# Hybrid windowed and causal attention with a mixture of experts on eight cores: four input transfers, high products of two tiles ahead, other engine orders

### What does this kernel compute?

```python
x = x + conv_ref(gn(x), ...)            # x: (32, 16, 16, 256); gn over 32 groups of 8 channels in each image
t = tokens(x)
t = t + attn_ref(ln(t), w_qkv, w_out)   # causal attention, 16 heads of 16
t = t + ffn_ref(ln(t), gate_w, ...)     # 8 experts, the best 2 of each token

def conv_ref(x, Wq, Wk, Wv, bv, Wo, bo, logit_scale, cpb_w1, cpb_b1, cpb_w2):
    # windows of 8 x 8, shifted by 4; 16 heads of 16
    q, k, v = xw @ Wq.T, xw @ Wk.T, xw @ Wv.T + bv
    qn, kn = q / max(norm(q), 1e-12), k / max(norm(k), 1e-12)
    logits = einsum('bhnd,bhmd->bhnm', qn, kn) * exp(min(logit_scale, LOG100))
    logits = logits + 16.0 * sigmoid(bias)   # bias: relu(table @ cpb_w1.T + cpb_b1) @ cpb_w2.T, looked up by position
    return roll_back((softmax(where(mask, -inf, logits)) @ v) @ Wo.T + bo)
```

### What does the change do?

- The first pair's input comes in four transfers of 128 KB (one for each channel half and image) in place of two of 256 KB, two issued by ScalarE and two by SyncE, and VectorE's statistics go through them in the order in which they are issued.
- The second half of the first weights (chunk 1) is issued by ScalarE behind its input transfers instead of by SyncE.
- ScalarE's high parts of the input are two phases, G2b (first image) and G2c (second image), so that the copies of the v weights (P2) stand between them.
- The high by high products of the first two tiles (G3a.0, G3b.0) come first, and all their products with a low part follow in a new phase, G3e.0.
- The orders of TensorE, ScalarE and VectorE are others throughout, and the fills stand in other places: 60 of them instead of 70, of which 8 stand ahead of G2a.1 and G3c.0, where there were none.

Of each engine's order the first three lines are shown.

```diff
@@ -71,32 +71,32 @@
 
 ORDER = {engine: [(name, int(pair)) for name, pair in (item.split(".") for item in order.split())] for engine, order in {
     "tensor": """
-        G2a.0 G2b.0 G3a.0 G3b.0 G2a.1 G2b.1 T1.0 G3c.0 G3d.0 T2.0 G3a.1 G3b.1 G3c.1 G3d.1 T3.0 G4k.0 T6.0 G4q.0 M0.0 M1.0 Mr0.0
-        G4q.1 Ws1.0 M2.0 G4k.1 M0.1 M3.0 M1.1 Ws0.0 Mr0.1 Wv1.0 Mr1.0 M2.1 Wv0.0 Ws2.0 Ws3.0 B.0 M3.1 Ws0.1 Mr1.1 Wv2.0 Wv3.0 Ws3.1
-        Wt0.0 Wt1.0 Wt2.0 Wt3.0 Ws2.1 WOt0.0 Ws1.1 WOt1.0 WOp0.0 WOp1.0 Wv3.1 Wv2.1 Wv1.1 Wv0.1 Wt3.1 Wt2.1 Wt1.1 Wt0.1 L1t0.0
...
+        G2a.0 G2b.0 G3a.0 G3b.0 G3e.0 G2a.1 T1.0 G2b.1 T2.0 G3c.0 G3d.0 G3a.1 G3b.1 G3c.1 T3.0 G3d.1 G4q.0 T6.0 G4k.0 M0.0 M1.0
+        Mr0.0 G4q.1 Ws1.0 M2.0 G4k.1 Ws0.0 M0.1 M3.0 M1.1 Wv0.0 Mr1.0 M2.1 Ws2.0 Mr0.1 B.0 Wv1.0 Ws3.0 Ws0.1 M3.1 Wv3.0 Wt0.0 Mr1.1
+        Wt1.0 Ws3.1 Wv2.0 WOt0.0 Ws2.1 Wt3.0 Wt2.0 WOp0.0 WOt1.0 Ws1.1 Wv3.1 WOp1.0 Wv0.1 Wv1.1 Wv2.1 Wt1.1 Wt0.1 Wt3.1 Wt2.1 WOt0.1
...
         X5.1 X6.1 E2s.1 X7.1
     """,
     "scalar": """
-        G2b.0 P2.0 G3a.0 G3b.0 G2b.1 G3c.0 G3d.0 T2.0 G3a.1 G3n.0 G3b.1 T2x.0 G3c.1 G3d.1 G4k.0 G4q.0 G3n.1 G4o.0 Mr0.0 P4.0 G4q.1
-        Ws1.0 G4k.1 P3.0 Ws0.0 Wv1.0 Mr1.0 Mr0.1 Wv0.0 Ws2.0 Ws3.0 P6.0 G4o.1 Ws0.1 Mr1.1 Wv2.0 Wv3.0 Ws3.1 Ws2.1 WOt0.0 WOt1.0
-        Ws1.1 Wv3.1 Wv2.1 Wv1.1 L1n.0 Wv0.1 L1y.0 WOt1.1 L1t1.0 WOt0.1 L1t0.0 L1n.1 L2q.0 L1y.1 L1t0.1 L1t1.1 L2k.0 L2q.1 L2k.1
...
+        G2b.0 P2.0 G2c.0 G3a.0 G3b.0 T2.0 G2b.1 G2c.1 G3c.0 G3d.0 G3a.1 G3n.0 T2x.0 G3b.1 G3c.1 G3d.1 G4q.0 G4k.0 G3n.1 Mr0.0 P3.0
+        G4o.0 G4q.1 Ws1.0 G4k.1 Ws0.0 P4.0 G4o.1 Wv0.0 Mr1.0 Ws2.0 Mr0.1 P6.0 Wv1.0 Ws3.0 Ws0.1 Wv3.0 Mr1.1 Ws3.1 Wv2.0 WOt0.0 Ws2.1
+        WOt1.0 Ws1.1 Wv3.1 Wv0.1 Wv1.1 L1n.0 Wv2.1 L1y.0 WOt0.1 L1t0.0 WOt1.1 L1t1.0 L1n.1 L2q.0 L1y.1 L1t0.1 L1t1.1 L2k.0 L2q.1
...
     """,
     "vector": """
-        G1.0 G2a.0 G2b.0 P1h.0 P1.0 G3x0.0 P2.0 G1.1 G2a.1 G3x1.0 G2b.1 G3a.0 T1.0 G3x0.1 G3x1.1 G3b.0 G3c.0 G3d.0 G3n.0 T2.0 G3m.0
-        G3a.1 T3.0 G3b.1 G3c.1 G3d.1 T5.0 G4b.0 G3n.1 M0.0 M1.0 G3m.1 G4b.1 M2.0 Ws1.0 M0.1 M3.0 M1.1 Ws0.0 M2.1 Ws2.0 Ws3.0 B.0
-        M3.1 R.0 R.1 Ws0.1 Wt0.0 Wt2.0 Wt3.0 Wt1.0 Ws3.1 WOt0.0 Ws2.1 WOt1.0 Ws1.1 WOp0.0 WOp1.0 L1n.0 Wt3.1 Wt2.1 Wt0.1 Wt1.1
...
+        G1.0 G2a.0 G2b.0 P1h.0 P1.0 G3x0.0 P2.0 G1.1 G2a.1 T1.0 G3x1.0 G3a.0 G2b.1 G3b.0 G3x0.1 G3x1.1 T2.0 G3c.0 G3d.0 G3n.0 G3a.1
+        G3m.0 G3b.1 T3.0 G3c.1 G3d.1 G3n.1 G4b.0 T5.0 M0.0 M1.0 G3m.1 M2.0 G4b.1 Ws1.0 Ws0.0 M0.1 M3.0 M1.1 M2.1 Ws2.0 B.0 R.0 R.1
+        Ws3.0 M3.1 Wt0.0 Ws0.1 Wt1.0 Ws3.1 WOt0.0 Wt3.0 Wt2.0 Ws2.1 WOp0.0 WOt1.0 Ws1.1 WOp1.0 L1n.0 Wt0.1 Wt1.1 Wt3.1 Wt2.1 WOt0.1
...
     """,
     "gpsimd": """
         P3a.0 P3b.0 P4a.0 P4b.0 P4c.0 P4d.0 P5a.0 P5b.0 P5c.0 P5d.0 P5e.0 P5f.0 P5g.0 P5h.0 P6.0
@@ -108,7 +108,7 @@
 
 
 
-FILL = {("M0", 0): 7, ("M1", 0): 2, ("Mr0", 0): 7, ("G4q", 1): 5, ("Ws1", 0): 2, ("M0", 1): 5, ("M1", 1): 2, ("Ws1", 1): 1, ("Wt2", 1): 3, ("Wt1", 1): 1, ("WOt0", 1): 1, ("L2q", 0): 1, ("L2k", 0): 1, ("LM1a", 0): 6, ("LM2a", 0): 2, ("LM2a", 1): 5, ("LM1r", 0): 5, ("LM1b", 1): 6, ("S12", 0): 1, ("LT2", 0): 2, ("LT1", 1): 1, ("S23", 1): 2, ("LT2", 1): 2}
+FILL = {("G2a", 1): 2, ("G3c", 0): 6, ("G3b", 1): 1, ("T6", 0): 2, ("M0", 0): 4, ("Mr0", 0): 9, ("Ws1", 0): 2, ("M0", 1): 4, ("M3", 0): 3, ("Wv0", 0): 2, ("Mr1", 0): 2, ("Ws0", 1): 3, ("Wt2", 1): 1, ("L1t1", 0): 1, ("L2q", 0): 2, ("L1t0", 1): 3, ("LM1a", 0): 4, ("LM2c", 0): 1, ("S12", 0): 1, ("LM1b", 1): 2, ("V10", 0): 2, ("LM2r", 0): 2, ("LOt2", 1): 1}
 
 SPOT = {}
 
@@ -132,7 +132,7 @@
          "E2t": (1,), "E2s": (2,), "X0": (2,), "X1": (2,), "X2": (2,), "X3": (2,), "X4": (2,), "X5": (2,), "X6": (2,), "X7": (2,)}
 SIZES["B"] = (1,)
 
-FILLED_BY = {"V10": "V11", "V12": "V13", "V20": "V21", "V22": "V23"}
+FILLED_BY = {(f"V{blk}{m}", p): f"V{blk}{m + 1}" for blk in (1, 2) for m in (0, 2) for p in range(PAIRS)} | {("G3a", 0): "G3e", ("G3b", 0): "G3e"}
 BANKS = 8
 
 
@@ -153,7 +153,7 @@
             given[phase, p, k] = (b, begun[b], before)
             begun[b] += 1
             for m in range(b, b + size):
-                holder[m], until[m] = (phase, p, k), place[FILLED_BY.get(phase, phase), p]
+                holder[m], until[m] = (phase, p, k), place[FILLED_BY.get((phase, p), phase), p]
     return given
 
 
@@ -173,7 +173,7 @@
 PER = {
 
     "gn_mean": dict(G1=4), "gn_dev": dict(G2a=1), "gn_seed": dict(G2b=1), "gn_scale": dict(G2b=1),
-    "gn_norm": dict(G2b=4), "gn_y": dict(G3x0=2, G3x1=2), "xparts": dict(G3x0=1, G3x1=1),
+    "gn_norm": dict(G2b=2, G2c=2), "gn_y": dict(G3x0=2, G3x1=2), "xparts": dict(G3x0=1, G3x1=1),
 
 
     "qk_red": dict(G3a=1, G3b=1, G3c=1, G3d=1), "qk_ss": dict(G3n=1),
@@ -330,7 +330,7 @@
         S = {name: sem(name) for name in PER}
         identb_loaded, ident_loaded, avg_loaded, cpb_loaded, consts_loaded, later_loaded = (
             sem("identb_loaded"), sem("ident_loaded"), sem("avg_loaded"), sem("cpb_loaded"), sem("consts_loaded"), sem("later_loaded"))
-        x_first = [sem(f"x_first_{k}") for k in range(CT)]
+        x_first = [sem(f"x_first_{n}") for n in range(4)]
         x_second = sem("x_second")
         avg_made = sem("avg_made")
         xnat_loaded, res_ready, y_stored = ([sem(f"{name}_{p}") for p in range(PAIRS)] for name in ("xnat_loaded", "res_ready", "y_stored"))
@@ -364,12 +364,17 @@
         def free_of(phase, i, n=0):
             return free[BUF[phase, i, n][0]]
 
+        def chunk(n):
+            first, (a, b) = P * sum(hi - lo for _, (lo, hi) in W_CHUNKS[:n]), W_CHUNKS[n][1]
+            return w_all[first:first + P * (b - a)].rearrange("(p c) -> p c", p=P)
         block = ctx.enter_context(nc.Block())
 
         @block.sync
         def _(sp):
 
-            sp.dma_start(gn_c[0][:, 1], x_chan[0, 1]).then_inc(x_first[1], 16)
+            for img in range(2):
+                sp.dma_start(gn_c[0][:, 1, 256 * img:256 * img + 256], x_chan[0, 1, :, 256 * img:256 * img + 256]).then_inc(x_first[2 + img], 16)
             for n, (k, (a, b)) in enumerate(W_CHUNKS):
                 if n == 4:
                     sp.dma_start(gn_c[1][:], x_chan[1].rearrange("c p t -> p c t")).then_inc(x_second, 16)
@@ -381,8 +386,8 @@
                 if n == 8:
                     for p in range(PAIRS):
                         sp.dma_start(res[p][:], x_nat[p].rearrange("(t p) d -> p t d", p=P)).then_inc(xnat_loaded[p], 16)
-                at_n = P * sum(hi - lo for _, (lo, hi) in W_CHUNKS[:n])
-                sp.dma_start(raw[k][:, a:b], w_all[at_n:at_n + P * (b - a)].rearrange("(p c) -> p c", p=P)).then_inc(w_loaded[n], 16)
+                if n != 1:
+                    sp.dma_start(raw[k][:, a:b], chunk(n)).then_inc(w_loaded[n], 16)
 
             sp.wait_ge(pads_ready, 1)
             for dst, src in ((later_q[:], c_later_q), (later_k[:], c_later_k), (tri[:], c_tri),
@@ -442,7 +447,9 @@
 
         @block.scalar
         def _(act):
-            act.dma_start(gn_c[0][:, 0], x_chan[0, 0]).then_inc(x_first[0], 16)
+            for img in range(2):
+                act.dma_start(gn_c[0][:, 0, 256 * img:256 * img + 256], x_chan[0, 0, :, 256 * img:256 * img + 256]).then_inc(x_first[img], 16)
+            act.dma_start(raw[1][:, W_CQK:W_CV], chunk(1)).then_inc(w_loaded[1], 16)
             act.preload_act_table_set("natural_log_exp_and_others")
 
             def rsqrt_seed(phase, i, val, mid, dst, seed, bias=None):
@@ -490,8 +497,11 @@
                     sm = sn["G1", i]
                     filled(act, "G2b", i)
                     rsqrt_seed("G2b", i, bank("G2b", i)[:, 0:NT], sm[:, 3], sm[:, 4], "gn_seed", eps[:])
+                if phase in ("G2b", "G2c"):
+                    sm = sn["G1", i]
                     wait(act, S["gn_scale"], at("gn_scale", "G2b", i, 1))
-                    for n in (0, 2, 1, 3):
+                    for n in (0, 2) if phase == "G2b" else (1, 3):
                         own = slice(256 * (n % 2), 256 * (n % 2) + 256)
                         act.activation(s_h[i][:, n // 2, own], gn_c[i][:, n // 2, own], ACT.Identity, bias=sm[:, 7, n:n + 1],
                                        scale=sm[:, 6, n:n + 1]).then_inc(S["gn_norm"], 1)
@@ -725,13 +735,13 @@
                 if phase == "G1":
 
                     own, st = mv["G1", i], st6[i]
-                    for k, n in enumerate(range(4)):
+                    for k, n in enumerate((0, 2, 1, 3)):
                         if i == 0:
-                            v.wait_ge(x_first[n // 2], 16)
+                            v.wait_ge(x_first[n], 16)
                         elif k == 0:
                             v.wait_ge(x_second, 16)
                         v.bn_stats(st[:, n, :], gn_c[i][:, n // 2, 256 * (n % 2):256 * (n % 2) + 256]).then_inc(v_step, 1)
-                    for k, n in enumerate(range(4)):
+                    for k, n in enumerate((0, 2, 1, 3)):
                         wait(v, v_step, at("v_step", "G1", i, k + 1))
```

(81 more changed lines are left out.)

### What did one profiled run look like?

The page is one execution under the profiler, slowest core; times in us unless marked ns, Lnnn a source line. Parts: engine busy times, 40 slices in busy tenths (PEclk is TensorE's granted clock), DMA queues, the critical chain, the costliest instruction groups (busy, mean ns, idle before and its releaser), DMA issues. The chain is left out here.

```text
span 255.0 us, 8442 instructions; the slowest of 8 cores (248.9 to 255.0 us)
## 1 busy us (share of the span) xinstructions
PE 219.8 (86%) x3664; PEld 165.7 (65%) x3664; DVE 158.3 (62%) x340; ACT 114.1 (45%) x202; POOL 22.2 (9%) x32
## 2 busy tenths in 40 slices
PE   1689998776594997998989898899989999999994
PEld 1667885444473886784763655567656988688883
DVE  0679688692446394774979830142514778989875
ACT  2266686743334144628394177757494141200000
POOL 7000000041110000000019600000000000000000
PEclk9997999996557598999999999999999999999999
DMA  5969800000000000000000000000000000000202
...
DMA packets 6467, 9.04 MB, mean 35 GB/s; under 512 B 1508, under 2 KB 4896, under 8 KB 6176
## 3 DMA queue, kind: packets, MB, share of 16 engines
...
...
q10 hardware_dynamic: 144, 0.26, 0.3%
...
## 5 line engine op out<-in xcount | busy, mean ns | idle before, releaser
L932 PE MATMUL ps<-w_h,s_h 128*128 128x512 f32 (+1 forms) x140 | 50.0, 357 | 1.4 <-issue 0.5
L932 PE MATMUL ps<-w_h,s_l 128*128 128x512 f32 (+1 forms) x140 | 48.5, 346 | 0.0
L932 PE MATMUL ps<-w_l,s_h 128*128 128x512 f32 (+1 forms) x140 | 48.5, 346 | 0.0
L673 DVE SCALAR_TENSOR_TENSOR res<-ps,gates,res 128x256 f32<-128x256 f32 x64 | 30.6, 483 | 5.2 <-PE ps L932 1.7
L856 DVE TENSOR_REDUCE lm<-ps 128x4 bf16<-128x1024 f32 (+1 forms) x24 | 27.7, 1215 | 8.2 <-PE ps L1197 8.1
L932 PEld LDWEIGHTS ps<-w_h,s_h 128*128 128x128 f32 x140 | 26.7, 191 | 6.6 <-issue 1.9
L932 PEld LDWEIGHTS ps<-w_h,s_l 128*128 128x128 f32 x140 | 26.9, 192 | 3.4
L932 PEld LDWEIGHTS ps<-w_l,s_h 128*128 128x128 f32 x140 | 26.9, 192 | 3.1
L589 ACT ACTIVATE probs<-ps 128x768 f32<-128x768 f32 x32 | 23.8, 812 | 10.0 <-PE ps L1232 10.0
L432 POOL TENSOR_TENSOR w_l<-w_raw,w_h 128x512 fp32r<-128x512 f32 (+1 forms) x14 | 16.3, 1189 | 121.0 <-ACT w_h L470 105.1
L955 PE MATMUL ps<-identb 128*128 128x512 bf16 x70 | 19.6, 391 | 1.7 <-DVE cm L808 0.8
...
## 6 DMA issues: line engine op xcount, KB each, us to landing
...
```

The lines of the kernel that those rows point to most:

```text
L673: v.scalar_tensor_tensor(res[i][:, t, :], bank(phase, i)[:, D * k:D * k + D], gates[i][:, 4, t, e:e + 1], res[i][:, t, :], ALU.mult, ALU.a ...
L932: o = pe.matmul(dst, lhs[a](k), rhs[b](k), start=n == 0, stop=n == len(terms) - 1)
```

### How fast was the old version?

| | us |
|---|---|
| median of three runs | 254.71 (254.5 to 254.97) |
| profiled execution, its own time | 256.8 |
| its span on the slowest core | 255.0 (cores 248.9 to 255.0) |
| TensorE busy (matmul) | 219.8 (86%) |
| VectorE busy | 158.3 (62%) |
| ScalarE busy | 114.1 (45%) |
| GpSimd busy | 22.2 (9%) |
| fill matmuls (L955), 70 of them, busy | 19.6 |
| granted TensorE clock, mean by core | 0.926 to 0.945 |

### Did it help?

Run time went down by 2.9%.

The changed kernel took 248.59 us (median) against 254.84 us; the ratio of the runs is 0.9711, with a 95% interval of 0.9624 to 0.9799, so it is 7.4 us faster (0.0289 of 254.84), by the interval 5.1 to 9.6 us. One of its four executions fell into a slower state of the chip (257.41 us, two cores at a granted clock of 0.85), and the ratios and means of this document leave such executions out. The profiled execution took 248.25 us, and its cores span 241.7 to 246.4 us. Core 6 is the slowest.

What follows compares the result with a forecast made beforehand. The change was taken to act in the first 30 us, where TensorE waits for VectorE and ScalarE, and TensorE, 86% busy, to carry the gain almost whole: -0.5 + 0.5 - 1.7 - 0.4 = -2.1 us, so 252.6 us, between 249.8 and 255.4.

Steps and rivals of the forecast that it cites:

- the orders behind the projections: Window attention onward: no gain from new orders was priced, only ten fewer fills over the whole kernel at 0.4 us.
- 3 us lost at half clock: 60 to 80 us, clock 0.59: new window-attention order lengthens it by 6 us, giving 255.6 us; chance of slower 0.22.
- The clock in the projections: Three 2 us stretches at clock 0.81, 0.50, 0.83: at 2.4 GHz, held behind eight fills, 1.7 us less.
- The start: Input landing in quarters: at most three of four statistics (1.06 us) hide under the transfers; 0.5 us gained.
- The 0.5 us given back by work ahead of the second low part: VectorE's bias-table work now stands ahead of the low part handed over at 20.46 us; estimated at 0.5 us lost.
- The fills: Ten fewer over the whole kernel gain 0.4 us, as most stand where TensorE would wait anyway.

### Why the prediction had the direction right and the size wrong

The change made the kernel 7.4 us faster (ratio 0.9711, 0.9624 to 0.9799), where 2.1 us were forecast. The main cause is the new orders behind the projections, and among them those of the window attention, in company with the new front (the input in four transfers, the high products ahead, and the orders up to the first M0). With the new front alone the kernel gained 3.0 us; the new orders behind it brought the other 4.4 us (1.5 to 7.1). Taking the window orders out of the whole change cost 4.2 us (1.6 to 6.7 by the intervals), taking the input part out 2.3 us and the causal orders 1.6 us; of the three only the first is clear of zero, and it is not clear of the input's. Behind the new front and with the old causal orders the window orders were worth 2.7 us (0.7 to 4.7). In the kernel before they lost 1.8 us.

**The step that failed: the orders behind the projections.** The prediction priced all that follows the projections at 0.4 us, ten fewer fills, and met the window attention only as a risk (3 us lost at half clock). It went the other way. From the first Ws matmul to LM1a the mean of the cores fell from 69.3 to 66.2 us. The idle time of TensorE there that the profile puts down to no engine and no transfer of data fell from 10.9 us to 7.2 us (means), and its granted clock rose from 0.79 to 0.86. Not all of this is the window orders' doing: with the new front and the old window orders the idle time was already 9.3 us (8.8 us with the causal orders too). Put into that last kernel, the new window orders brought the first Ws matmul 0.9 us forward, shortened the window attention by 1.0 us and what lies behind it by 0.9 us.

**What those idle times are: TensorE waits for its instructions.** Core 3 before:

```profile
60.08 0.43 PE L1105 MATMUL ps<-neg,pick 16*64 16x64 bf16 x29 [1.34 <-issue]
```

TensorE ran 125 and 124 recorded matmuls, each with its weight load, from this wait to the next and the next. The profile's instruction queue moved 30 packets of 16,384 bytes in the whole run, and one of them was on its way from 57.41 to 58.74 us, when the idle time began. In the eleven profiled executions, with different orders, the window attention has 544 such waits over 0.5 us. All stand at the same place of every 256 recorded TensorE instructions, give or take one, on every core and whatever phase is there. Each ended 1.19 to 1.60 us after the end of its block's packet, and at none of the 1,232 places of this kind did TensorE go on sooner than 1.19 us after it; where there was no wait, the packet had come earlier. The Trainium skill, "Runtime: NRT & Kernel Launch", section "Instruction fetch mechanics", says that instructions are fetched in 16 KiB blocks of 256 and that crossing into the next is mostly hidden. These traces agree with the size and the distance. They differ in the hiding: stretches of 64x64 and 16x64 matmuls waited 0.9 to 2.0 us at such a place before the change, seven times on each core. The waits go with the change of orders: seven over 0.5 us on every core before, four to seven after. That an order waits less because it puts long matmuls between the short ones, which gives the packet more time, is argued and was not tested alone.

**The clock in the projections, 1.7 us: the price right, the gain not kept.** The prediction expected the clock to hold behind eight fills and the gain to stay. The clock did hold: from 18 to 28 us it is 1.00 on all 40 cores of the five profiled executions with the new projections, where 26 of 48 cores in the six with the old ones had a reduced clock. A reduced clock cost what was forecast: with the old projections the time from the first statistics to the end of the last projection matmul was 28.9 us on those 26 cores and 27.3 us on the 22 at full clock, 1.6 us less. But the new projections took 28.5 us at full clock (27.8 to 30.3 on 40 cores). Nine fills now stand in that stretch, busy for 2.5 us. So the mean from before to after is 28.4 and 28.3 us, a gain of 0.1 us. The new front without its input part does account for 2.1 us (3.0 less 0.9), near the forecast, but that is luck: it came later, in the window attention under its old orders, which fell from 69.5 us to 67.6 us. Why it came there was not settled.

**The start, 0.5 us: a term sized too small.** The sum reckoned with statistics hidden under the transfers. What moved was the landing. With two transfers of 256 KB the first statistics started at 4.2 to 8.7 us, depending on the core, and 24 of 48 cores in six profiled executions started at 5.4 us or later; with four of 128 KB, 1 of 40 in five did. The cores started 1.7 us earlier in the mean. The input part gave 0.9 us alone (0.5 us in the mean of the cores); undoing it in the whole change cost 2.3 us.

**The 0.5 us given back by work ahead of the second low part: the size about right.** From the first statistics to the end of that low part it took 13.7 us (mean of the cores) before and 14.1 us after, 0.4 us more, and from 0.1 us less to 1.3 us more by core. On most cores the first projection matmul is late already, by 0.1 to 0.6 us; how much is VectorE's bias-table work was not parted from it.

**The fills: a right remark with a wrong conclusion.** Fills do stand where TensorE would wait: cutting 16 of the 34 behind the window attention with the old orders gave nothing (0.9998), the idle time rising by 1.8 us on one core. But with the new causal orders the same number fewer went with a gain of 3.0 us, and the first causal scores started 17.3 us after LM1a and not 25.9 us (core 3). In the whole change TensorE's busy time behind LM1a fell by 4.0 us and its idle time rose by 0.2 us (core 3).

**What stays open.** The parts don't add. Part of this is the spread of the cores, since the slowest sets the time. The window orders' loss of 1.8 us in the kernel before is all spread: the mean of the cores didn't move (251.1 and 251.2 us), but the slowest stood 3.3 us above the mean in place of 2.5 us. By the mean of the cores the causal orders are worth 2.4 us alone and 1.6 us behind the new front. What is left by that measure is that the window orders are worth nothing in the kernel before and 2.6 us behind the new front. Why they need it was not settled; which small matmuls stand at the block boundaries differs between the two, but no run changed that alone.
